# A fused two-layer kernel: y of the second batch from rounded parts, shorter expert routes, and small low parts on VectorE

## Chip, cores, metric

One core of a Trainium2 chip. The metric is device time of one execution in microseconds (us). Matrix products run on TensorE (PE), elementwise work on VectorE (DVE), ScalarE (ACT) and GpSimd (POOL); SyncE (SP) issues most transfers.

## The reference

Eight batches (b) of 128 tokens with 512 features. Two layers, each a conditional projection followed by a mixture of low-rank experts, each added to x. Cut to what matters:

```python
# layer 0: 4 experts, rank 16, top 2
c = x @ W.T + b + 2 * (x @ lora_A[slot]) @ lora_B[slot]
gates = softmax(top2(c @ Wr.T))
x1 = x + 4 * sum_e gates[e] * (c @ A0[e].T) @ B0[e].T
# layer 1: 8 experts, rank 16, top 2
y = x1 @ V[slot].T                      # V[slot]: a 512x512 matrix for each batch
gates = top2(softmax(y @ Wg.T)), normalised
out = x1 + y @ Wb.T + bb + sum_e gates[e] * (y @ A1[e].T) @ B1[e].T
```

Inputs and outputs are float32.

## The kernel before

Everything is written by hand in one block: each engine has its own list of instructions, which it works off in order, and semaphores tie the lists together. So an instruction that waits holds back all that stands behind it on its engine.

A float32 product on TensorE is made in one of two ways. *Plain*: float32 operands, one product per 128 rows of the contraction (K = 4), which shows as two records each. *Rounded parts*: both operands are split into a rounded high part (fp32r, a cast on ScalarE, names ending in h or hi) and a low part (float32 minus high part, a subtraction on VectorE or GpSimd, names ending in l or lo); three products, high times high, high times low and low times high, are summed.

*Layer 0.* A fold of W with the router and A0 is made first. Then `q0_batch` (L679) multiplies x with it for all batches, in two units: batches 0 and 1, batches 2 to 7 (`UNIT`, L109). `h0_copy` (L318), `h0_transpose` (L690), `h0T_copy` (L326) and `q0_lora` (L694) add the LoRA part of a unit. `route0` (L518) makes the gates of a unit on VectorE and multiplies them into hw0; `hw0_transpose`, `hw0T_copy` and `hw0T_low` (L545) bring it into rounded parts; `delta0_half` (L709) makes x's change on TensorE, two batches at a time, which VectorE adds to xT (`x1_early`, `x1_half`).

*Layer 1*, batch by batch: y (`y_plain` L729 or `y_product` L742), `y_copy`, `y_transpose`, a cast to yTh and a subtraction to yTl, the mix product with `[Wg; A1; Wb]` (`mix_first`, `mix_second`; plain for batch 0, rounded after that), `route1` (L609), hw1, its transposition (`hw_transpose` L759), and `add_delta0` and `low_rank` into the same banks. `finish` adds x. The loop of L889 puts y of batch b + 1 ahead of the mix of batch b, so that TensorE has work while the other engines make b's parts.

y is plain for batches 0 to 2 (`FIRST = 3`); from batch 3 on it is from rounded parts, whose casts (`x_hi`, `cond_hi`) stand in ScalarE's list and whose subtractions (`cond_lo`, `x_lo`) in VectorE's, two batches ahead. V[slot] of a batch comes into one of three buffers `cond1f`; its load waits until the buffer's last reader is done.

`route` (L482) ranks experts by pairs: a pair (e, j) counts against e where j's logit is greater, or equal with j < e.

```python
TT(r["gt"][:], lj, le, ALU.is_gt).then_inc(chain, 1)
TT(r["eq"][:], lj, le, ALU.is_equal).then_inc(chain, 1)
TT(r["low"][:], logits, r["top"][:].to_broadcast([T, nb, e]), ALU.subtract).then_inc(low_ready, 1)
TT(nar(r["eqm"][:]), nar(r["eq"][:]), lowm, ALU.mult).then_inc(chain, 1)
TT(r["ahead"][:], r["gt"][:], r["eqm"][:], ALU.add).then_inc(chain, 1)
```

The exponential of `low` is made on ScalarE meanwhile (`exp0`, `exp1`).

The low parts of the small weights (up0l, up0b, up1l and the bias's) are subtractions on GpSimd (L283 to L296), as is the part of mix1l for the first columns of the mix (L298 to L301); the rest of mix1l is one subtraction on VectorE (L629). GpSimd's part begins once hw0 of all batches is ready.

Of the kernel before, what the change touches and what calls it, by code (L numbers as in the profile page):

```python
# [5 lines left out]
def adaln_ffn_kernel(nc, xT_dram, xn_dram, head_dram, lora_dram, up0_dram, cond1_dram,  # L6
# [29 lines left out]
    with ctx:  # L36
# [12 lines left out]
        C_LOW0 = C_ID + P  # L49
        C_LOW1 = C_LOW0 + E0 * E0  # L50
        C_MINE = C_LOW1 + E1 * E1
# [4 lines left out]
        ident = head[:, C_ID:C_LOW0]  # L56
        low0 = head[:, C_LOW0:C_LOW1]
        low1 = head[:, C_LOW1:C_MINE]
# [46 lines left out]
        def route_tiles(tag, nb, e):  # L105
            return {n: sb(f"{n}{tag}", [T, nb] + s) for n, s in dict(
                lg=[e], top=[1], low=[e], ex=[e], gt=[e, e], eq=[e, e], eqm=[e, e], ahead=[e, e],
                rank=[e], w=[e], total=[1], inv=[1], gate=[e]).items()}
# [90 lines left out]
        low1_ready = sem("low1_ready")  # L199
# [8 lines left out]
        stored = [sem(f"stored{s}") for s in range(2)]  # L208

# [3 lines left out]
        def _(sp):  # L213
# [27 lines left out]
            load_x(1)  # L241
            load_x(2)
# [3 lines left out]
            sp.dma_start(up1f[:], up1_dram).then_inc(up1_in, 16)  # L246
# [20 lines left out]
        def _(pool):  # L267
# [15 lines left out]
            pool.wait_ge(pads_set, 7)  # L283
            pool.wait_ge(up0_hi, 1)
            TT(up0l[0:U0], up0f[0:U0], up0h[0:U0].bitcast(fp32), ALU.subtract).then_inc(up0_lo, 1)
            pool.wait_ge(up0_lo, 1)
            pool.wait_ge(hw0_ready, 2)
            TT(up0b[0:U0], up0f[0:U0], up0h[0:U0].bitcast(fp32), ALU.subtract).then_inc(up0b_lo, 1)
            pool.wait_ge(up0b_lo, 1)
            pool.wait_ge(up1_hi, 1)  # L290
            TT(up1l[:], up1f[:], up1h[:].bitcast(fp32), ALU.subtract).then_inc(up1_lo, 1)
            pool.wait_ge(up1_lo, 1)
            pool.wait_ge(bias1_hi, 1)
            at = slice(U0 + 32, 2 * U0)
            TT(up0b[at], biasf[at], up0b[at].bitcast(fp32), ALU.subtract).then_inc(bias1_lo, 1)
            pool.wait_ge(bias1_lo, 1)  # L296
# [10 lines left out]
        def _(act):  # L307
# [38 lines left out]
            def cond_hi(b, half):  # L346
                p = b % 2
                if half == 0:
                    act.wait_ge(cond1_in[b % 3], 16 * (b // 3 + 1))
                    if b >= FIRST + 2:  # L350
# [646 lines left out]
```

## Time and profile before

| | |
|---|---|
| median of 3 runs | 99.8 us (99.66 to 100.16) |
| profiled execution | 99.39 us |
| its span in the trace | 97.3 us |
| TensorE busy | 92.3 us (95%), 560 products |
| VectorE, ScalarE, GpSimd busy | 61.1 us (63%), 35.1 us (36%), 14.5 us (15%) |
| TensorE's granted clock | 9 of 9 tenths or more in all 40 slices |

The span runs from the first to the last instruction that the profiler records; the execution's own time has some 2 us around it. Busy time of TensorE is an upper bound of its work, since products are pipelined and their ends are modelled: the distance from one product's start to the next is the better measure. All times in the trace are in us from the span's start. The page also gives idle times ahead of a group of instructions and what ended them; idle time of an engine that nobody waits for costs nothing.

### The profile page before, as it was taken

The page shows a single profiled execution, that of the slowest core. Times are in us where ns is not written, and L with a number is a line of the kernel's source. Part 1 is how long each engine was busy: PE and PEld are TensorE (multiplying, and loading weights), DVE is VectorE, ACT ScalarE, POOL GpSimd, SP SyncE. Part 2 cuts the span into 40 slices and gives each one's busy share as a digit, 9 for nine tenths or more (in the row PEclk, how much of TensorE's full clock was granted, in tenths as well). Part 3 has the DMA queues.
Part 4 walks back from the last instruction along what each step waited for, and adds up shares of the span by engine and source line. Part 5 has one row for each costly group of instructions (what it writes and reads, how often), then busy time and mean ns, then how long its engine had stood idle before and what let it go on. Part 6 is the DMA issues. An engine that isn't in the chain of part 4 may idle for free.

```text
span 97.3 us, 1626 instructions
## 1 busy us (share of the span) xinstructions
PE 92.3 (95%) x560; PEld 77.7 (80%) x560; DVE 61.1 (63%) x194; ACT 35.1 (36%) x71; POOL 14.5 (15%) x19
## 2 busy tenths in 40 slices
PE   3999999999999999999999999999999999999960
PEld 2489899884347595699799889989988988999950
DVE  1000537460586792799995999689779784369470
ACT  4002252521198034800870582285078004130110
POOL 0770022590009930000000000000000000000000
PEclk9999999999999999999999999999999999999999
DMA  1999999999998950069955910020020020020006
GB/s 13 320 405 231 407 434 410 424 411 421 402 394 313 370 226 10 0 189 409 355 232 104 395 43 7 15 93 0 0 108 7 0 108 0 3 108 0 0 5 210
DMA packets 4909, 18.45 MB, mean 190 GB/s; under 512 B 676, under 2 KB 932, under 8 KB 3878
## 3 DMA queue, kind: packets, MB, share of 16 engines
q1 hardware_dynamic: 3604, 15.87, 43.3%
q10 hardware_dynamic: 1154, 1.97, 5.4%
q0 software_dynamic: 144, 0.52, 1.3%
q8 instruction: 4, 0.07, 0.2%
q14 instruction: 3, 0.02, 0.1%
HBM read 16.26 MB, written 2.10 MB: 189 GB/s over the span
## 4 chain that ended last, share of the span: by engine, by line
PE 77%; DVE 13%; ACT 5%; issue 1%
PE bank L811 7%; PE bank L809 7%; PE bank L810 7%; PE bank L686 7%; PE bank L738 5%; PE bank L754 5%; PE bank L669 5%; PE bank L749 4%; PE bank L674 4%; PE bank L803 3%; ACT mix1h L373 3%; PE bank L756 2%; DVE cond1l L558 2%; DVE mix1l L629 2%; PE bank L725 2%; PE bank L788 2%
## 5 line engine op out<-in xcount | busy, mean ns | idle before, releaser
L809 PE MATMUL bank<-mix1h,yTh 128*128 128x256 f32 (+1 forms) x52 | 16.2, 312 | 0.0
L811 PE MATMUL bank<-mix1h,yTl 128*128 128x256 f32 (+1 forms) x52 | 16.1, 309 | 0.0
L810 PE MATMUL bank<-mix1l,yTh 128*128 128x256 f32 (+1 forms) x52 | 16.0, 308 | 0.0
L558 DVE TENSOR_TENSOR cond1l<-cond1f,cond1h 128x1024 fp32r<-128x1024 f32 x10 | 12.1, 1219 | 1.0 <-ACT cond1h L353 0.8
L738 PE MATMUL bank<-cond1f,xT 128*128 128x512 f32 x24 | 11.3, 594 | 0.0
L353 ACT CAST cond1h<-cond1f 128x1024 fp32r<-128x1024 f32 x10 | 10.5, 1048 | 0.0
L393 ACT ACTIVATE ex<-low 128x8 f32<-128x8 f32 x8 | 1.7, 209 | 24.3 <-DVE low L500 24.3
L810 PEld LDWEIGHTS bank<-mix1l,yTh 128*128 128x128 f32 x52 | 9.8, 189 | 0.0
L809 PEld LDWEIGHTS bank<-mix1h,yTh 128*128 128x128 f32 x52 | 9.8, 189 | 0.0
L811 PEld LDWEIGHTS bank<-mix1h,yTl 128*128 128x128 f32 x52 | 9.8, 188 | 0.0
L686 PE MATMUL bank<-left,xT 128*128 128x84 f32 x64 | 7.8, 273 | 0.0
L686 PEld LDWEIGHTS bank<-left,xT 128*128 128x128 f32 x64 | 7.5, 192 | 0.1
L738 PEld LDWEIGHTS bank<-cond1f,xT 128*128 128x128 f32 x24 | 4.2, 190 | 3.5 <-issue 3.5
L606 DVE TENSOR_TENSOR yTl<-bank,yTh 128x512 fp32r<-128x512 f32 x7 | 4.8, 685 | 2.3 <-ACT yTh L385 2.3
L669 PE MATMUL bank<-warm 128*128 128x512 f32 (+1 forms) x6 | 4.5, 925 | 1.5 <-DVE warm L456 1.5
L754 PE MATMUL bank<-cond1h,x1l 128*128 128x512 f32 x20 | 5.9, 415 | 0.0
L301 POOL TENSOR_TENSOR mix1l<-mix1f,mix1h 128x784 fp32r<-128x784 f32 x2 | 4.7, 2346 | 7.3 <-DVE hw L540 7.3
L749 PE MATMUL bank<-cond1h,x1h 128*128 128x512 f32 x20 | 5.4, 393 | 0.0
L397 ACT CAST hw1Th<-bank 128x128 fp32r<-128x128 f32 x8 | 2.1, 266 | 8.9 <-PE bank L767 8.9
L385 ACT CAST yTh<-bank 128x512 fp32r<-128x512 f32 x7 | 4.1, 588 | 3.1 <-PE bank L803 3.1
L379 ACT COPY y_sb<-bank 128x512 f32<-128x512 f32 x8 | 4.7, 588 | 1.0 <-PE bank L756 0.8
L788 PE MATMUL bank<-up1h,hw1Th 128*128 128x256 f32 x16 | 4.7, 295 | 0.2 <-DVE hw1Tl L588 0.2
(110 smaller groups left out, 184.3 us busy)
## 6 DMA issues: line engine op xcount, KB each, us to landing
cond1f<-cond_dram SPq DMA_DIRECT2D x8, 1024.0 KB, 6.3
xT<-xT_dram SPq DMA_DIRECT2D x4, 512.0 KB, 8.0
xn<-xn_dram SPq DMA_DIRECT2D x4, 512.0 KB, 6.9
out_dram<-out_sb ACTq DMA_DIRECT2D x7, 256.0 KB, 2.0
mix1f<-mix_dram SPq DMA_DIRECT2D x1, 784.0 KB, 12.9
head<-head_dram SPq DMA_DIRECT2D x1, 512.0 KB, 4.2
mix1f<-mix_dram SPq DMA_DIRECT2D x1, 512.0 KB, 13.7
head<-head_dram SPq DMA_DIRECT2D x1, 392.0 KB, 3.4
```

What stands on the lines that cost most here:

```text
L353: copy(cond1h[p][:, ks], cond1f[b % 3][:, ks]).then_inc(cond1_hi, 1)
L558: TT(cond1l[p][:, ks], cond1f[b % 3][:, ks], cond1h[p][:, ks].bitcast(fp32), ALU.subtract).then_inc(cond1_lo, 1)
L606: TT(yTl[b % 2][:], yT_ps[:].rearrange("p (k t) -> p k t", k=K), yTh[b % 2][:].bitcast(fp32), ALU.subtract).then_inc(yT_lo, 1)
L669: mm(bank[5][:, 0:n], warm[:, 0:P], warm[:, 0:n], start=True, stop=True)
L686: last = mm(q0_ps[u][:, (b - UNIT[u][0]) // 2, to], xT[:, b, k], left[:, k, b // 2, at], start=k == 0 and b == UNIT[u][0], stop=False, ski ...
L738: last = mm(y_ps[b][:], xT[:, b, k], cond1f[b % 3][:, k], start=k == 0, stop=k == K - 1)
L749: mm(y_ps[b][:], x1h[p][:, k], cond1h[p][:, k], start=k == 0, stop=False)
L754: mm(y_ps[b][:], x1l[p][:, k], cond1h[p][:, k], start=False, stop=False)
L788: mm(ps, hw1Th[p][:], up1h[:, cols], start=False, stop=False, skip_group_check=True)
L809: mm(ps, yTh[b % 2][:, k], h[:, k], start=k == 0, stop=False, skip_group_check=True)
L810: mm(ps, yTh[b % 2][:, k], l[:, k], start=False, stop=False, skip_group_check=True)
L811: return mm(ps, yTl[b % 2][:, k], h[:, k], start=False, stop=k == K - 1, skip_group_check=True)
```

## The change

Three things are changed, and a few places in the lists that follow from them.

- y is plain for batches 0 and 2 only (`PLAIN`). Batch 1 comes from rounded parts, whose casts and subtractions are put into the lists of ScalarE and VectorE during layer 0. `y_product` waits for each part just ahead of the products that read it.
- `route` forms one difference per pair and compares it with a table (zero, or minus the least normal float where j < e), in place of gt, eq, eqm and their sum. With one batch at a time the maximum is negated and goes into the exponential as its bias, so `low` falls away there.
- The low parts of up0, up1 and the bias go from GpSimd to VectorE, and up0b's from GpSimd to a copy of up0l on ScalarE. The casts of up0 and up1 stand earlier in ScalarE's list, up1's load earlier in SP's.

```diff
+    PLAIN = (0, 2)
+    ROUND = [b for b in range(NB) if b not in PLAIN]
+    NTH = {b: i for i, b in enumerate(ROUND)}
...
-                if 3 <= b < FIRST + 3:
+                if b - 3 in PLAIN:
                     sp.wait_ge(y_done, b - 2)
-                elif b >= FIRST + 3:
-                    sp.wait_ge(cond1_lo, 2 * (b - 2 - FIRST))
+                elif b >= 3:
+                    sp.wait_ge(cond1_lo, 2 * (NTH[b - 3] + 1))
...
             load_x(1)
+            sp.dma_start(up1f[:], up1_dram).then_inc(up1_in, 16)
             load_x(2)
             load_x(3)
             sp.wait_ge(slots_in, 16)
             load_cond(0)
-            sp.dma_start(up1f[:], up1_dram).then_inc(up1_in, 16)
...
-            h0_copy(0)
             act.wait_ge(up0_in, 16)
             copy(up0h[:], up0f[:]).then_inc(up0_hi, 1)
+            h0_copy(0)
             h0T_copy(0)
...
             def exp1(b):
-                act.wait_ge(low1_ready, b + 1)
-                nc.scalar.activation(r1["ex"][:], r1["low"][:], ACT.Exp).then_inc(ex1_ready, 1)
+                act.wait_ge(route1_step, ROUTE1 * b + 1)
+                act.wait_ge(top1_ready, b + 1)
+                nc.scalar.activation(r1["ex"][:, 0], r1["lg"][:, 0], ACT.Exp, bias=r1["top"][:, 0]).then_inc(ex1_ready, 1)
...
             exp0(0)
-            hw0T_copy(0)
             act.wait_ge(up1_in, 16)
             copy(up1h[:], up1f[:]).then_inc(up1_hi, 1)
+            hw0T_copy(0)
             act.wait_ge(bias1_in, 32)
             copy(up0b[U0:2 * U0], biasf[U0:2 * U0]).then_inc(bias1_hi, 1)
+            act.wait_ge(up0_lo, 1)
+            copy(up0b[0:U0], up0l[0:U0]).then_inc(up0b_lo, 1)
             h0_copy(1)
+            cond_hi(1, 0)
+            cond_hi(1, 1)
+            x_hi(1)
             h0T_copy(1)
+            y_copy(0)
             exp0(1)
-            y_copy(0)
...
+            dve.wait_ge(up0_hi, 1)
+            TT(up0l[0:U0], up0f[0:U0], up0h[0:U0].bitcast(fp32), ALU.subtract).then_inc(up0_lo, 1)
...
-                TT(r["gt"][:], lj, le, ALU.is_gt).then_inc(chain, 1)
-                TT(r["eq"][:], lj, le, ALU.is_equal).then_inc(chain, 1)
+                TT(r["over"][:], lj, le, ALU.subtract).then_inc(chain, 1)
...
-                TT(nar(r["eqm"][:]), nar(r["eq"][:]), lowm, ALU.mult).then_inc(chain, 1)
-                after(4)
-                TT(r["ahead"][:], r["gt"][:], r["eqm"][:], ALU.add).then_inc(chain, 1)
+                TT(nar(r["ahead"][:]), nar(r["over"][:]), tiem, ALU.is_gt).then_inc(chain, 1)
...
             route0(0)
+            dve.wait_ge(up1_hi, 1)
+            TT(up1l[:], up1f[:], up1h[:].bitcast(fp32), ALU.subtract).then_inc(up1_lo, 1)
             hw0T_low(0)
             x1_early(0)
             x1_early(1)
+            dve.wait_ge(bias1_hi, 1)
+            at = slice(U0 + 32, 2 * U0)
+            TT(up0b[at], biasf[at], up0b[at].bitcast(fp32), ALU.subtract).then_inc(bias1_lo, 1)
+            cond_lo(1, 0)
+            cond_lo(1, 1)
+            x_lo(1)
             route0(1)
...
                 if half == 0:
-                    pe.wait_ge(y_ready, b)
-                    pe.wait_ge(x1_lo, b - FIRST + 1)
-                    pe.wait_ge(cond1_lo, 2 * (b - FIRST + 1))
+                    if b >= 2:
+                        pe.wait_ge(y_ready, b)
+                    pe.wait_ge(x1_hi, n + 1)
+                    pe.wait_ge(cond1_hi, 2 * n + 2)
                     for k in range(K):
                         mm(y_ps[b][:], x1h[p][:, k], cond1h[p][:, k], start=k == 0, stop=False)
+                    pe.wait_ge(cond1_lo, 2 * n + 1)
                     for k in range(K // 2):
                         mm(y_ps[b][:], x1h[p][:, k], cond1l[p][:, k], start=False, stop=False)
                 else:
+                    pe.wait_ge(x1_lo, n + 1)
...
-            y_plain(1, 0)
+            y_product(1, 0)
             y_transpose(0)
-            y_plain(1, 1)
+            y_product(1, 1)
```

What this makes of ScalarE's list between the first exponential and the mix casts; `h_1` is h0 of batches 2 to 7, `warm` the buffer of y's transpose of batch 0. Before:

```order
L364 ACTIVATE ex<-low 128x8
L369 CAST hw0T<-bank 128x256
L406 CAST up1h<-up1f 128x512
L408 CAST up0b<-biasf 64x512
L323 COPY h_1<-bank 128x3x16 x2
L328 COPY h0T<-bank 128x128
L364 ACTIVATE ex<-low 128x24
L379 COPY y_sb<-bank 128x512
L373 CAST mix1h<-mix1f 128x784 x2
```

With the change:

```order
L354 ACTIVATE ex<-low 128x8
L396 CAST up1h<-up1f 128x512
L359 CAST hw0T<-bank 128x256
L399 CAST up0b<-biasf 64x512
L401 COPY up0b<-up0l 64x512
L313 COPY h_1<-bank 128x3x16 x2
L343 CAST cond1h<-cond1f 128x1024 x2
L350 CAST x1h<-xT 128x512
L318 COPY h0T<-bank 128x128
L369 COPY y_sb<-bank 128x512
L354 ACTIVATE ex<-low 128x24
L363 CAST mix1h<-mix1f 128x784 x2
```

Three casts for batch 1 now stand ahead of the copy of h0T, and y's copy of batch 0 stands ahead of the second exponential.

VectorE's list from the hw0 products of batches 0 and 1 to the first exponential's reader in the second route. Before:

```order
L533 TENSOR_TENSOR hw<-bank,gate 128x128 x2
L549 TENSOR_TENSOR hw0T<-bank,hw0T 64x256
L575 TENSOR_TENSOR xT<-bank,xT 128x256 x4
L524 COPY lg<-bank 128x24
L496 TENSOR_REDUCE top<-lg 128x6
L497 TENSOR_TENSOR gt<-lg 128x96
L498 TENSOR_TENSOR eq<-lg 128x96
L500 TENSOR_TENSOR low<-lg,top 128x24
L502 TENSOR_TENSOR eqm<-eq,head 128x96
L504 TENSOR_TENSOR ahead<-gt,eqm 128x96
L506 TENSOR_REDUCE rank<-ahead 128x24
```

With the change:

```order
L535 TENSOR_TENSOR hw<-bank,gate 128x128 x2
L625 TENSOR_TENSOR up1l<-up1f,up1h 128x512
L551 TENSOR_TENSOR hw0T<-bank,hw0T 64x256
L577 TENSOR_TENSOR xT<-bank,xT 128x256 x4
L631 TENSOR_TENSOR up0b<-biasf,up0b 32x512
L560 TENSOR_TENSOR cond1l<-cond1f,cond1h 128x1024 x2
L568 TENSOR_TENSOR x1l<-xT,x1h 128x512
L526 COPY lg<-bank 128x24
L499 TENSOR_REDUCE top<-lg 128x6
L500 TENSOR_TENSOR over<-lg 128x96
L503 TENSOR_TENSOR low<-lg,top 128x24
L506 TENSOR_TENSOR ahead<-over,head 128x96
```

Five subtractions stand ahead of the second route that were not in this list before, and the route has two rows less.

A route of one batch (layer 1), before:

```order
L612 COPY lg<-bank 128x8
L496 TENSOR_REDUCE top<-lg 128x1
L497 TENSOR_TENSOR gt<-lg 128x64
L498 TENSOR_TENSOR eq<-lg 128x64
L500 TENSOR_TENSOR low<-lg,top 128x8
L502 TENSOR_TENSOR eqm<-eq,head 128x64
L504 TENSOR_TENSOR ahead<-gt,eqm 128x64
```

With the change:

```order
L613 COPY lg<-bank 128x8
L496 TENSOR_REDUCE top<-lg 128x1
L500 TENSOR_TENSOR over<-lg 128x64
L506 TENSOR_TENSOR ahead<-over,head 128x64
```

Three rows are gone, and the rest of the route stands as it was.

## Rows read from the trace of the kernel before

**Rows 1.** Chain that ended last, core 0: start us, us, what.

```profile
29.98 2.22 DVE mix1l L629
...
47.15 0.36 DVE hw L616
47.55 0.33 PE bank L767
```

**Rows 2.** Timeline of PE, 32 to 81: start us, us, engine, line, operation, tiles, shapes, count, [idle before].

```profile
32.98 0.38 PE L725 MATMUL bank<-hw0T,up0h 128*128 128x256 f32 x1 [0.24 <-DVE hw0T L549]
...
46.84 0.61 PE L751 MATMUL bank<-cond1l,x1h 128*128 128x512 f32 x2
...
48.07 0.47 PE L754 MATMUL bank<-cond1h,x1l 128*128 128x512 f32 x1
...
79.88 0.62 PE L751 MATMUL bank<-cond1l,x1h 128*128 128x512 f32 x2
...
80.80 0.48 PE L754 MATMUL bank<-cond1h,x1l 128*128 128x512 f32 x1
```

**Rows 3.** Chain again: a half of a plain y, four products of a rounded one.

```profile
36.87 1.72 PE bank L738 x4
...
71.06 0.92 PE bank L749 x4
```

**Rows 4.** Groups by line, forms apart: line, operation, tiles, shapes, count | busy us, mean ns | idle.

```profile
L558 DVE TENSOR_TENSOR cond1l<-cond1f,cond1h 128x1024 fp32r<-128x1024 f32 x10 | 12.1, 1219 | 1.0 <-ACT cond1h L353 0.8
...
L353 ACT CAST cond1h<-cond1f 128x1024 fp32r<-128x1024 f32 x10 | 10.5, 1048 | 0.0
...
L566 DVE TENSOR_TENSOR x1l<-xT,x1h 128x512 fp32r<-128x512 f32 x5 | 3.4, 683 | 0.0
...
L360 ACT CAST x1h<-xT 128x512 fp32r<-128x512 f32 x5 | 3.1, 617 | 0.9 <-issue 0.9
```

**Rows 5.** SP's timeline, and the DMA issues of 10 to 10.6 (KB, us to landing).

```profile
10.41 0.37 SPq L230 DMA_DIRECT2D cond1f<-cond_dram  x1
...
cond1f<-cond_dram SPq DMA_DIRECT2D x1, 1024.0 KB, 11.4
```

**Rows 6.** Timeline of ACT, 23 to 30.

```profile
23.07 0.27 ACT L328 COPY h0T<-bank 128x128 f32<-128x128 f32 x1 [1.56 <-PE bank L692]
26.33 0.22 ACT L364 ACTIVATE ex<-low 128x24 f32<-128x24 f32 x1 [2.99 <-DVE low L500]
...
26.92 1.59 ACT L373 CAST mix1h<-mix1f 128x784 fp32r<-128x784 f32 x2
...
28.89 1.05 ACT L373 CAST mix1h<-mix1f 128x1024 fp32r<-128x1024 f32 x1
```

**Rows 7.** Timeline of PE, at L698 of the second unit.

```profile
24.59 0.85 PE L698 MATMUL bank<-own_lora,h0T 128*128 128x408 f32 x2
```

**Rows 8.** Timeline of DVE, the route of batches 2 to 7.

```profile
25.47 0.18 DVE L524 COPY lg<-bank 128x24 f32<-128x24 f32 x1 [4.04 <-PE bank L698]
...
25.95 0.25 DVE L498 TENSOR_TENSOR eq<-lg 128x96 f32<-128x96 f32 x1
26.12 0.17 DVE L500 TENSOR_TENSOR low<-lg,top 128x24 f32<-128x24 f32 x1
26.24 0.26 DVE L502 TENSOR_TENSOR eqm<-eq,head 128x96 f32<-128x96 f32 x1
26.53 0.26 DVE L504 TENSOR_TENSOR ahead<-gt,eqm 128x96 f32<-128x96 f32 x1
```

**Rows 9.** Timeline of POOL, its two pieces of mix1l.

```profile
29.26 1.86 POOL L301 TENSOR_TENSOR mix1l<-mix1f,mix1h 128x784 fp32r<-128x784 f32 x1 [7.30 <-DVE hw L540]
...
31.09 2.83 POOL L301 TENSOR_TENSOR mix1l<-mix1f,mix1h 128x784 fp32r<-128x784 f32 x1
```

**Rows 10.** Timeline of DVE, the route of batch 1.

```profile
45.39 0.22 DVE L497 TENSOR_TENSOR gt<-lg 128x64 f32<-128x64 f32 x1
...
46.03 0.23 DVE L504 TENSOR_TENSOR ahead<-gt,eqm 128x64 f32<-128x64 f32 x1
```

More of the change, by code:

```diff
@@ L106, in route_tiles @@
             return {n: sb(f"{n}{tag}", [T, nb] + s) for n, s in dict(
-                lg=[e], top=[1], low=[e], ex=[e], gt=[e, e], eq=[e, e], eqm=[e, e], ahead=[e, e],
+                lg=[e], top=[1], low=[e], ex=[e], over=[e, e], ahead=[e, e],
                 rank=[e], w=[e], total=[1], inv=[1], gate=[e]).items()}
@@ L480, in _, with route @@
                     ALU.mult, ALU.mult).then_inc(own_ready, 1)
-            def route(r, logits, nb, e, low, chain, at, low_ready, ex_ready, b):
+            dve.wait_ge(up0_hi, 1)
+            TT(up0l[0:U0], up0f[0:U0], up0h[0:U0].bitcast(fp32), ALU.subtract).then_inc(up0_lo, 1)
+            def route(r, logits, nb, e, tie, chain, at, top_ready, ex_ready, b):
                 def after(n):
@@ L511, in route @@
                                                ).then_inc(chain, 1)
-                after(7)
+                after(4)
                 nc.vector.reduce_sum(r["total"][:].rearrange("p b a -> p (b a)"), r["w"][:], AX.X).then_inc(chain, 1)
-                after(8)
+                after(5)
                 nc.vector.reciprocal(r["inv"][:], r["total"][:]).then_inc(chain, 1)
-                after(9)
+                after(6)
             def route0(u):
-                chain = 11 * u
+                chain = 9 * u
                 b0, b1 = UNIT[u]
@@ L525, in route0 @@
                                       ).then_inc(route0_step, 1)
-                route(r0[u], r0[u]["lg"][:], nb, E0, low0, route0_step, chain + 1, low0_ready, ex0_ready, u)
+                route(r0[u], r0[u]["lg"][:], nb, E0, tie0, route0_step, chain + 1, low0_ready, ex0_ready, u)
                 nc.vector.scalar_tensor_tensor(r0[u]["gate"][:], r0[u]["w"][:], FFN0_SCALE,
@@ L529, in route0 @@
                                                ALU.mult, ALU.mult).then_inc(route0_step, 1)
-                dve.wait_ge(route0_step, chain + 11)
+                dve.wait_ge(route0_step, chain + 9)
                 for p in range(2):
@@ L552, in cond_lo @@
             def cond_lo(b, half):
-                p = b % 2
-                dve.wait_ge(cond1_hi, 2 * (b - FIRST) + half + 1)
-                if half == 0 and b >= FIRST + 2:
-                    dve.wait_ge(y_done, b - 1)
+                p = NTH[b] % 2
+                dve.wait_ge(cond1_hi, 2 * NTH[b] + half + 1)
+                if half == 0 and NTH[b] >= 2:
+                    dve.wait_ge(y_done, ROUND[NTH[b] - 2] + 1)
                 ks = slice(half * K // 2, (half + 1) * K // 2)
@@ L635, in _ @@
             for b in range(1, NB - 2):
-                if b > 1 and b + 2 >= FIRST:
+                if b > 1 and b + 2 in ROUND:
                     cond_lo(b + 2, 0)
@@ L965, with tie @@
     CA = E1 + E1 * R + D // 2
[L967 to L968 removed]
+    def tie(e):
+        least = np.float32(np.finfo(np.float32).tiny)
+        return np.tile(-least * np.tril(np.ones((e, e), np.float32), -1).reshape(1, e * e), (P, 1))
     mix = rows(np.concatenate([Wg, A1.reshape(E1 * R, D), np.asarray(L1_ffn_W_base)]))
```

98 lines of the change are left out of this document (43 added, 55 removed).

## Prediction

> **What bounds the kernel now.** I read the page's busy shares first. TensorE is busy nearly throughout, so only two things shorten the span: less work on TensorE, or a wait of TensorE that goes away. The second view is the chain that ended last. It runs through TensorE almost everywhere and leaves it for long at two places [rows 1]. At the first, ScalarE's casts of the mix weights, VectorE's subtraction that makes mix1l (2.22 us from 29.98), and the low part of hw0T behind it release the delta product of batches 2 and 3 at 32.98. At the second, VectorE works without a pause from y's low part of batch 1 to the hw of its route at 47.15, which releases a transposition at 47.55. TensorE's timeline gives what each place costs. At 32.98 it stood idle for 0.24 us [rows 2]. At 47.55 I compare one stretch with its counterpart at the last y product: from the start of L751 to that of L754 takes 48.07 - 46.84 = 1.23 us here and 80.80 - 79.88 = 0.92 us there, so 0.31 us is lost [rows 2].
>
> The third reading is what a y product costs. A plain half takes 1.72 us, so a batch 3.44 us [rows 3]. Four products of rounded parts take 0.92 us, so the twelve of a batch 2.76 us [rows 3]. Batch 1 in rounded parts takes 0.68 us of work off TensorE. The question is whether TensorE can use them.
>
> **The change, part by part.** *What y(1) in rounded parts adds.* Two casts of 1048 ns and one of about 617 ns on ScalarE, two subtractions of 1219 ns and one of 683 ns on VectorE [rows 4]; successive ones overlap by about 0.1 us. They need the second condition matrix. Its load is issued at 10.41 and lands 11.4 us later, at 21.81 [rows 5]. The change moves only up1's load, ahead of this one before and after, so the same bytes stand in front and I keep 21.81.
>
> On ScalarE the three casts stand ahead of h0T's copy, which before began at 23.07 [rows 6]. Counted from the landing: casts start about 21.88, end 22.93, 23.88 and 24.40, and h0T is ready at 24.56 (its copy takes 0.27). TensorE's L698 needs it; before, it began at 24.59 [rows 7] behind the plain product of batch 0. Now it begins near 24.73, 0.14 us later. Whatever the shorter route of batches 0 and 1 and the earlier up0 and up1 casts save before this point is swallowed here: all wait for the landing. I cost those parts at nothing; their cover is this wait.
>
> On VectorE the subtractions stand ahead of route0(1): 22.97 to 24.18, to 25.29, and x's to 25.89, so that the route's first row begins at 25.82 where it was 25.47 [rows 8]: 0.35 us late. The route then gives back its removed rows. The step from eq to low was 26.12 - 25.95 = 0.17, from eqm to ahead 26.53 - 26.24 = 0.29 [rows 8], so the gates come 0.46 us sooner after its start. Net, hw0 is ready 0.11 us earlier.
>
> *The path to 32.98.* In the route, low began 0.65 us after the start and took about as long as the 0.17 that eq's row took from it; without eq it ends at 25.82 + 0.65 = 26.47, and the exponential runs from 26.51; before from 26.33 [rows 6]. Before, y(0)'s copy came behind it and the mix casts at 26.92 [rows 6]. Now that copy stands ahead and lies in ScalarE's idle time, so the mix casts follow the exponential (0.22 us, overlapped by 0.1) at about 26.64: 0.28 us earlier. The last of them moves from 28.89 [rows 6] to 28.61, if yT(0) is there for the copy ahead of it. It is: from 24.73 TensorE needs L698's 0.85 us [rows 7], of which the next overlaps some 0.15, then six products of 0.23 to 26.8 and y(0)'s transpositions, about 0.45 (0.92 less two products [rows 2]), to 27.3. VectorE can begin mix1l at 29.69.
>
> What mix1l then takes hangs on GpSimd, which makes its own two pieces of mix1l by the same operation, with both inputs in SBUF. The first ran from 29.26 for 1.86 us, the second from 31.09 for 2.83 [rows 9]. VectorE's subtraction of 128x1024, 1219 ns elsewhere [rows 4], began at 29.98 and took 2.22 [rows 1]: it ended 1.08 us after GpSimd's first piece did, at 31.12, and GpSimd's second is stretched until about 1.7 us behind that. So I read the rows as taking turns: whoever started first runs through, and VectorE's end is GpSimd's start plus 1.86 plus 1.08. GpSimd starts when hw0 is ready, 0.11 us earlier, so the subtraction ends at 32.09 in place of 32.20 although VectorE comes 0.29 sooner, and the delta product starts **0.11 us** earlier. Bounds: this 0.11, and 0.29 if the duration did not change. TensorE itself could start no earlier than 32.98 - 0.24 - 0.11 = 32.63, 0.35 sooner.
>
> The Trainium skill (SBUF — State Buffer, "SBUF: two separate sides") has it so: for a VectorE operation with two SBUF inputs against a GpSimd one that reads SBUF, the port pair is an exclusive lock, held for the whole instruction, not a share of bandwidth. The unstretched 1.86 and the stretched 2.22 agree. By that rule the sum below is 0.42; without it, with the 2.22 us unchanged, it would be 0.60.
>
> *Where the 0.68 us go.* TensorE takes six more products after 27.3, ends y(1) near 28.7 and then waits some 0.3 us for hw0. Work is turned into waiting, since the gates and not the product end last.
>
> *The second place.* The VectorE chain to 47.15 starts from TensorE's transposition of y(1), so it moves with TensorE. Its route loses eq, low and eqm; gt began at 45.39 and ahead at 46.03, 0.64 apart [rows 10]. Now ahead follows the one subtraction after its 0.22 us and a semaphore step of about 0.03: 0.25. The route is 0.39 us shorter against 0.31 lost. I take all **0.31 us**; bounds 0.2 (if the exponential on ScalarE, which now takes its bias from the maximum, is late) and 0.35. Later routes have no wait of TensorE behind them, and at the end the last exponential stands behind the same cast of hw1T as before: nothing.
>
> *Moves costed at nothing.* The low parts of up0, up1 and the bias take at most 683 ns each on VectorE [rows 4]; the first ends as route0(0)'s logits come, the second lies between that route and hw0T's cast, the third has VectorE to itself before 22.97. If their cover is gone (a late up1), that route is late by up to 0.7 us, and the landing still ends later. The copy of up0b (0.6 us on ScalarE) ends before h0(1) is copied. The load of the fifth condition matrix now waits for low parts made by 25.3, so it starts sooner and nothing waits for it.
>
> Sum: 0.11 + 0.31 = 0.42. The profiled execution took 99.39, 0.41 below the median of 99.8; it becomes 98.97, and the median **99.4**.
>
> **The rivals.**
> - *The change does more.* If the second matrix lands half a microsecond sooner, the casts, the route and mix1l all move with it: 0.11 + 0.5 + 0.31 = 0.92, a median of 98.9; with the duration of mix1l unchanged in place of turns it is 0.60, a median of 99.2. For it: TensorE has 0.68 us less to do. Against: the order of bytes is unchanged, and so is the pair that takes turns.
> - *The first gain is lost, the second halved.* A landing 0.1 us later, and an exponential that holds up the shorter routes: 0.2, a median of 99.6. Against: the exponential can be ready some 0.4 us before it is needed. No measurable difference.
> - *Slower: ScalarE's and VectorE's queues wait for the matrix.* h0T's copy and route0(1) now stand behind the landing. From 21.81 on, every tenth later moves 32.98 by a tenth. At 0.42 later, 22.23, nothing is left; a landing 1.5 us late costs 1.5 - 0.42 = 1.08, a median of 100.9. For it: one transfer among many, 11.4 us in flight. Against: it needs another order of the transfers, and this load is issued no later.
> - *It doesn't do what it says.* The rounded product of batch 1 could itself wait for its parts on TensorE. By the times above the last part is ready at 25.89 and wanted near 27.3, so it should not; this counts into the second rival.
>
> **How the numbers follow.** About 0.5% (0.5 us) is what a measurement can tell from no change. The forecast's own case (0.15 to 0.7 sooner, 99.1 to 99.65) gets 0.50, 0.22 of it beyond the bound and 0.28 within, since 0.42 lies just inside. "Does more" gets 0.21, the lost gain 0.16, slower 0.13. Faster 0.43, same 0.44, slower 0.13. The range takes "does more" with a margin of 0.3, the lost gain, and part of the late landing: 98.6 to 100.2; the likeliest case alone is 99.1 to 99.65.
>
> **What would show it.** Right: h0T's copy behind three casts that start near 21.9; route0(1) starting near 25.8; TensorE idle ahead of the hw0 transpositions of batches 2 to 7; mix1l on VectorE ending about 1.1 us after GpSimd's first piece; the delta product of batches 2 and 3 near 32.9; no wait ahead of hw1(1)'s transposition near 47; from there to the end the same durations. Wrong: casts that start well away from 21.9, mix1l back near 1.2 us beside GpSimd, or a new wait of TensorE after 33 us.

## The result, and the profile after

| | before | with the change |
|---|---|---|
| median of 18 runs each | 99.88 us (99.40 to 100.51) | 99.23 us (98.40 to 99.95) |
| ratio | | 0.9915 [0.9892, 0.9937] |
| profiled execution, span | 99.39, 97.3 | 98.61, 96.5 |

The kernel is faster by 0.85% (0.63 to 1.08%), which the runs tell from no change. The median of 99.23 lies in the range, and in the likeliest case's own (99.1 to 99.65). But the gain that the ratio gives, 0.85 us, is twice the 0.42 of the sum. That ratio leaves out three runs of the changed kernel (99.88, 99.89 and 99.95 us) that count as slow though their granted clock is 1.0; by the medians of all runs the gain is 0.65 us.

The page of the changed kernel has TensorE at 91.1 us where it had 92.3, on four products more:

```profile
PE 91.1 (94%) x564; PEld 78.3 (81%) x564; DVE 62.6 (65%) x172; ACT 38.9 (40%) x75; POOL 9.4 (10%) x15
```

The start of an execution wanders: the first q0 product of batches 0 and 1 begins at 10.96 in the profile of before, at 11.07 here, and between 10.96 and 11.73 over all fourteen profiles of this study. So I count distances from it, and down to the last low-rank product (TensorE's timelines, the first two lines of the kernel before, the other two of the changed one):

```profile
10.96 1.99 PE L686 MATMUL bank<-left,xT 128*128 128x84 f32 x16
...
94.09 0.28 PE L790 MATMUL bank<-up1h,hw1Tl 128*128 128x256 f32 x1
```
```profile
11.07 1.99 PE L695 MATMUL bank<-left,xT 128*128 128x84 f32 x16 [0.36 <-issue]
...
93.25 0.28 PE L802 MATMUL bank<-up1h,hw1Tl 128*128 128x256 f32 x1
```

To the delta product of batches 2 and 3 it is 22.02 before and 32.35 - 11.07 = 21.28 now: 0.74 us less. From there to the last low-rank product it is 61.11 before and 60.90 now. Of that 0.21, the second place gives 0.31 and the end takes 0.10 back. Together 0.74 + 0.31 - 0.10 = 0.95, less 0.11 for the later start: the 0.84 by which the last low-rank product comes earlier.

TensorE's timeline of the changed kernel (start us, us, engine, line, operation, tiles, shapes, count, idle before), lines that answer to [rows 2, 7]:

```profile
24.47 0.85 PE L707 MATMUL bank<-own_lora,h0T 128*128 128x408 f32 x2
...
27.90 0.63 PE L768 MATMUL bank<-cond1l,x1h 128*128 128x512 f32 x2
28.61 0.87 PE L714 MATMUL bank<-head,hw 128*128 128x128 f32 x6
29.32 2.80 PE L828 MATMUL bank<-mix1f,warm 128*128 128x392 f32 x8
32.35 0.39 PE L734 MATMUL bank<-hw0T,up0h 128*128 128x256 f32 x1 [0.23 <-DVE hw0T L551]
32.58 0.28 PE L735 MATMUL bank<-hw0T,up0l 128*128 128x256 f32 x1
...
46.20 0.62 PE L761 MATMUL bank<-cond1l,x1h 128*128 128x512 f32 x2
46.66 0.27 PE L779 MATMUL bank<-head,hw 128*128 128x128 f32 x1
...
47.12 1.17 PE L765 MATMUL bank<-cond1h,x1l 128*128 128x512 f32 x4
```

At the second place, L761 to L765 takes 47.12 - 46.20 = 0.92 us, the value of the undisturbed counterpart in [rows 2]: the loss is gone. At the first place TensorE still waits 0.23 us for the same tile, but earlier. This idle time is counted from a modelled end and is too small: from the first of the eight mix products to the second delta product it is 32.58 - 29.32 = 3.26 us here and 33.21 - 29.94 = 3.27 in the kernel before, against 2.75 in e6 and e11 below, where hw0T comes sooner. So about 0.5 us is lost at this place, before and after. Ahead of it a new wait has appeared, for the hw0 transposition. Its weight loads stand idle for 0.52 us, but the products lose less: from L768 to L714 it is 28.61 - 27.90 = 0.71 us, where the same two products take 0.46 further on (48.14 to 48.60), so 0.25 us. The timeline of the weight loads:

```profile
28.61 0.64 PEld L714 LDWEIGHTS bank<-head,hw 128*128 128x128 f32 x6 [0.52 <-DVE hw L542]
```

ScalarE's timeline, which answers to [rows 6]:

```profile
21.08 0.30 ACT L313 COPY h<-bank 128x48 f32<-128x48 f32 x2 [1.34 <-PE bank L695]
21.27 2.00 ACT L343 CAST cond1h<-cond1f 128x1024 fp32r<-128x1024 f32 x2
...
23.68 0.28 ACT L318 COPY h0T<-bank 128x128 f32<-128x128 f32 x1
...
26.04 0.22 ACT L354 ACTIVATE ex<-low 128x24 f32<-128x24 f32 x1 [0.79 <-DVE low L503]
...
28.13 1.05 ACT L363 CAST mix1h<-mix1f 128x1024 fp32r<-128x1024 f32 x1
```

The casts of batch 1 start at 21.27 with no wait, right behind h0's copy. The matrix was already there, as SP's and the DMA view show, which answer to [rows 5]: issued at 10.25, landed 10.9 us later, at 21.15 (the view gives the flight to 0.1 us).

```profile
10.25 0.37 SPq L234 DMA_DIRECT2D cond1f<-cond_dram  x1
```
```profile
cond1f<-cond_dram SPq DMA_DIRECT2D x1, 1024.0 KB, 10.9
```

VectorE's timeline, for [rows 1, 8, 10]:

```profile
25.35 0.18 DVE L526 COPY lg<-bank 128x24 f32<-128x24 f32 x1
...
25.83 0.18 DVE L503 TENSOR_TENSOR low<-lg,top 128x24 f32<-128x24 f32 x1
25.95 0.26 DVE L506 TENSOR_TENSOR ahead<-over,head 128x96 f32<-128x96 f32 x1
...
29.21 2.36 DVE L638 TENSOR_TENSOR mix1l<-mix1f,mix1h 128x1024 fp32r<-128x1024 f32 x1 [0.65 <-ACT mix1h L363]
...
44.76 0.21 DVE L500 TENSOR_TENSOR over<-lg 128x64 f32<-128x64 f32 x1
45.01 0.23 DVE L506 TENSOR_TENSOR ahead<-over,head 128x64 f32<-128x64 f32 x1
```

And GpSimd's first piece, for [rows 9]:

```profile
28.64 1.85 POOL L291 TENSOR_TENSOR mix1l<-mix1f,mix1h 128x784 fp32r<-128x784 f32 x1 [22.04 <-DVE hw L542]
```

VectorE's mix1l ends at 29.21 + 2.36 = 31.57, which is 1.08 us after GpSimd's 28.64 + 1.85 = 30.49: the same distance as in [rows 1, 9].

### The profile page after: what moved, and what is told of

It reads as the page before. It is cut to its first block, busy times and chain, and to the rows that moved or that the text cites. A ratio compares the mean times of both kernels' runs of the same rounds, so it can differ in the third digit from the quotient of the medians.

```text
span 96.5 us, 1620 instructions
## 1 busy us (share of the span) xinstructions
PE 91.1 (94%) x564; PEld 78.3 (81%) x564; DVE 62.6 (65%) x172; ACT 38.9 (40%) x75; POOL 9.4 (10%) x15
## 4 chain that ended last, share of the span: by engine, by line
PE 86%; DVE 6%; ACT 4%; issue 1%
PE bank L821 8%; PE bank L823 8%; PE bank L822 8%; PE bank L745 7%; PE bank L695 7%; PE bank L765 5%; PE bank L758 5%; PE bank L678 4%; PE bank L683 4%; PE bank L815 3%; ACT mix1h L363 3%; PE bank L734 3%; DVE mix1l L638 2%; PE bank L761 2%; PE bank L768 2%; PE bank L800 2%
## 5 line engine op out<-in xcount | busy, mean ns | idle before, releaser
L560 DVE TENSOR_TENSOR cond1l<-cond1f,cond1h 128x1024 fp32r<-128x1024 f32 x12 | 14.5, 1222 | 2.2 <-ACT cond1h L343 2.2
L343 ACT CAST cond1h<-cond1f 128x1024 fp32r<-128x1024 f32 x12 | 12.5, 1049 | 0.0
L384 ACT ACTIVATE ex<-lg,top 128x8 f32<-128x8 f32 x8 | 2.4, 302 | 22.4 <-DVE top L496 22.4
L745 PE MATMUL bank<-cond1f,xT 128*128 128x512 f32 x16 | 7.5, 595 | 0.0
L765 PE MATMUL bank<-cond1h,x1l 128*128 128x512 f32 x24 | 7.0, 415 | 0.0
L758 PE MATMUL bank<-cond1h,x1h 128*128 128x512 f32 x24 | 6.8, 406 | 0.0
L590 DVE TENSOR_TENSOR hw1Tl<-bank,hw1Th 128x128 fp32r<-128x128 f32 x8 | 2.3, 285 | 4.8 <-ACT hw1Th L388 4.8
```

Of the source, the lines that this page charges most:

```text
L343: copy(cond1h[p][:, ks], cond1f[b % 3][:, ks]).then_inc(cond1_hi, 1)
L560: TT(cond1l[p][:, ks], cond1f[b % 3][:, ks], cond1h[p][:, ks].bitcast(fp32), ALU.subtract).then_inc(cond1_lo, 1)
L745: last = mm(y_ps[b][:], xT[:, b, k], cond1f[b % 3][:, k], start=k == 0, stop=k == K - 1)
L758: mm(y_ps[b][:], x1h[p][:, k], cond1h[p][:, k], start=k == 0, stop=False)
L765: mm(y_ps[b][:], x1l[p][:, k], cond1h[p][:, k], start=False, stop=False)
```

## Experiments

Four things were open. Which part of the change brings the 0.74 us: the shorter routes, or y(1) in rounded parts? Did the matrix land sooner because up1's load was moved? Is the turn-taking of VectorE and GpSimd at mix1l a price that can be avoided? And what does it cost if the matrix is late? The table has every profile of the study; the sections below lean on it. "Landing" is that of the second condition matrix; landing and delta product are counted from the first q0 product (us), and the last column runs from the delta product to the last low-rank product.

| kernel | landing | delta product | delta to last |
|---|---|---|---|
| before | 10.85 | 22.02 | 61.11 |
| after | 10.08 | 21.28 | 60.90 |
| e10 (after again) | 10.03 | 21.27 | 60.89 |
| e1 (y(1) plain) | 9.81 | 21.31 | 61.18 |
| e9 (before, short routes) | 10.85 | 21.36 | 60.83 |
| e2 (old routes) | 10.07 | 21.99 | 61.11 |
| e7 (before, up1 early) | 10.01 | 22.02 | 61.12 |
| e3 (up1 late) | 9.86 | 21.30 | 60.93 |
| e8 (low parts on GpSimd) | 9.41 | 22.31 | 60.97 |
| e13 (matrix issued late) | 11.95 | 22.93 | 60.90 |
| e4 (GpSimd behind) | 11.62 | 21.89 | 61.09 |
| e12 (end alone) | 10.17 | 21.28 | 60.18 |
| e6 (both) | 10.11 | 20.59 | 60.38 |
| e11 (both, y(1) plain) | 11.05 | 20.95 | 60.49 |

**The changed kernel with y(1) plain.** The casts and subtractions of batch 1 are gone.

```diff
-    PLAIN = (0, 2)
+    PLAIN = (0, 1, 2)
...
-            cond_hi(1, 0)
-            cond_hi(1, 1)
-            x_hi(1)
...
-            cond_lo(1, 0)
-            cond_lo(1, 1)
-            x_lo(1)
...
-            y_product(1, 0)
+            y_plain(1, 0)
             y_transpose(0)
-            y_product(1, 1)
+            y_plain(1, 1)
```

> The changed kernel with y of batch 1 plain again (short routes and moved low parts kept). Theory: the rounded product is worth only what TensorE's own work adds once the gates are early, because hw0 and mix1l end just behind it. TensorE then does 0.68 us more, of which about 0.25 was idle ahead of hw0's transpositions and 0.23 ahead of the delta product of batches 2 and 3: that product starts 0.2 to 0.4 us later than in the changed kernel (32.35), near 32.7, and the run is 0.2 to 0.4 us longer. Rival A: the gates end last anyway, no difference (under 0.1 us). Rival B: the whole 0.68 us is lost. Rival C: without the three casts ahead of h0T the route starts earlier and the run is shorter.

Measured: 99.19 us, ratio 0.9928 [0.9900, 0.9957]. The delta product comes 21.31 us after the start, against 21.28 and 21.27 of the two profiles of the changed kernel. The 0.68 us of TensorE work that batch 1 saves in rounded parts are worth 0.03 there, as the expectation's rival A has it. (Its last column holds a single stall of 0.29 us of VectorE ahead of the last hw, which of the others only e11's profile has, with 0.30; without it, 60.89.)

**The kernel before with the short routes alone.** The body of `route` and its use of the maximum as bias, as in the change; nothing else.

```diff
-                TT(r["gt"][:], lj, le, ALU.is_gt).then_inc(chain, 1)
-                TT(r["eq"][:], lj, le, ALU.is_equal).then_inc(chain, 1)
+                TT(r["over"][:], lj, le, ALU.subtract).then_inc(chain, 1)
...
-                TT(nar(r["eqm"][:]), nar(r["eq"][:]), lowm, ALU.mult).then_inc(chain, 1)
-                after(4)
-                TT(r["ahead"][:], r["gt"][:], r["eqm"][:], ALU.add).then_inc(chain, 1)
+                TT(nar(r["ahead"][:]), nar(r["over"][:]), tiem, ALU.is_gt).then_inc(chain, 1)
```

> The kernel before with the short routes alone (y of batches 0 to 2 plain, low parts on GpSimd, loads as before). Theory: the gates are 0.46 us earlier, but TensorE's plain y of batch 1 ends at 29.15 and stands in front of hw0's transpositions: the delta product of batches 2 and 3 starts 0.2 to 0.3 us earlier (near 32.7), the wait at 47.55 of 0.31 us is gone, the end loses 0.1: 0.4 to 0.5 us shorter than before. Rival: the routes give all of the change (0.65 to 0.8 us), the rounded y of batch 1 nothing.

Measured: 99.15 us, 0.9903 [0.9868, 0.9939], the whole gain, which was the rival. It has 21.36 to the delta product although its matrix landed at 10.85, as late as in the kernel before; with y(1) plain nothing on ScalarE or VectorE waits for that landing. The stall at hw1(1) is gone as well (0.92 us between the two marks).

**The changed kernel with the old routes.** The same lines the other way round, and the exponential reads `low` again.

> The changed kernel with the old routes (gt, eq, low, eqm, ahead; exponential of low without a bias). Theory: hw0 of batches 2 to 7 0.46 us later, so GpSimd's part of mix1l, the end of VectorE's part and the delta product of batches 2 and 3 0.4 to 0.5 us later; the wait of 0.3 us ahead of the transposition of hw1 of batch 1 is back; at the end 0.1 us is won back since the exponential is 0.09 us shorter. Sum 0.6 to 0.7 us longer, about the kernel before. Rival: the shorter routes matter at one of the two places only, 0.3 us.

Measured: 100.11 us, 1.0016 [0.9992, 1.0040]: nothing is left. Both places are back. The delta product is at 21.99, and TensorE's timeline has the stall of [rows 2] again (48.30 - 47.06 = 1.24):

```profile
47.06 0.61 PE L757 MATMUL bank<-cond1l,x1h 128*128 128x512 f32 x2
47.78 0.33 PE L775 MATMUL bank<-head,hw 128*128 128x128 f32 x1
...
48.30 1.17 PE L761 MATMUL bank<-cond1h,x1l 128*128 128x512 f32 x4
```

So routes without the rest give all of it, and the rest without the routes nothing. The timeline of all engines of the same run shows the link between route and delta product: VectorE starts mix1l 0.28 us after GpSimd, and now takes 2.65 us for it, to end at 32.43, again 1.08 after GpSimd's first piece (29.50 and 1.85 of the two pieces' 4.64).

```profile
29.50 4.64 POOL L291 TENSOR_TENSOR mix1l<-mix1f,mix1h 128x784 fp32r<-128x784 f32 x2 [22.91 <-DVE hw L538]
29.78 2.65 DVE L634 TENSOR_TENSOR mix1l<-mix1f,mix1h 128x1024 fp32r<-128x1024 f32 x1 [0.36 <-ACT mix1h L363]
```

What counts is when hw0, the route's last row, is ready, since that starts GpSimd. From the first q0 product GpSimd starts at 18.30 in the kernel before and 18.28 here, at 17.57 in the changed kernel and 17.64 in e9: 0.7 us, as at the delta product. A first part of it is there already at the start of own_lora's product with h0T: 13.63 and 13.65 with the old routes, 13.40 and 13.43 with the short ones.

**The order of up1's load**, moved alone in the kernel before (e7), and moved back in the changed one, with its cast and its low part (e3).

```diff
             load_x(1)
+            sp.dma_start(up1f[:], up1_dram).then_inc(up1_in, 16)
             load_x(2)
             load_x(3)
             sp.wait_ge(slots_in, 16)
             load_cond(0)
-            sp.dma_start(up1f[:], up1_dram).then_inc(up1_in, 16)
```

> The kernel before with up1's load issued right behind the second pair of x, as in the change, and nothing else. It shows whether the second condition matrix lands sooner by the order of the loads: then near 21.15 in place of 21.81. If landings only scatter from execution to execution, it stays near 21.8 or falls anywhere between. The time is that of the kernel before within 0.2 us, since y of batch 1 needs that matrix only at 25 in it.

> The changed kernel with up1's load, cast and low part at their old places in the three lists. If the order of the loads sets when the second condition matrix lands, it lands near 21.8 in place of 21.15; its casts, route0(1) and the delta product of batches 2 and 3 then start 0.5 to 0.65 us later (28.56 becomes about 29.1 for hw0; 32.35 about 32.9). If landings scatter, there is no such step between this kernel and the changed one.

Measured: one run each, 99.98 us (e7) and 99.11 (e3). Neither distance moved with the load: 22.02 as before, 21.30 as after. The landing was 10.01 and 9.86, both sooner than in the kernel before, whichever order. So the earlier landing in the changed kernel's profile isn't the work of that move. Over the thirteen profiles other than the next one's, landings lie between 9.4 and 11.6. What sets them stays open.

**The matrix issued late.** Its load goes behind that of the first mix weights.

```diff
-            load_cond(1)
             load_mix(0)
+            load_cond(1)
             load_mix(1)
```

> The changed kernel with the load of the second condition matrix issued behind the first part of the mix weights (784 KB). Theory of the exposure: it lands about 2 us later (near 23.3), h0T's copy and the second route wait behind its casts, the distance from q0 to the delta product grows from 21.3 by 1.3 to 1.8 us, and the run by about as much. Rival: TensorE's idle time ahead of hw0's transpositions absorbs it, under 0.5 us.

Measured: 101.43 us (100.53 to 102.23 over four runs), 1.0179 [1.0121, 1.0237]: slower than both kernels. Each of the four is above the longest run of the kernel before, 100.48; without the longest of them, whose mean granted clock was 0.978, the median is 101.11. The timeline shows the rival "queues wait for the matrix" at work, and TensorE standing for h0T:

```profile
23.33 1.99 ACT L343 CAST cond1h<-cond1f 128x1024 fp32r<-128x1024 f32 x2 [1.67 <-DMA cond1f<-cond_dram]
24.41 2.36 DVE L560 TENSOR_TENSOR cond1l<-cond1f,cond1h 128x1024 fp32r<-128x1024 f32 x2 [2.10 <-ACT cond1h L343]
...
26.15 0.92 PE L707 MATMUL bank<-own_lora,h0T 128*128 128x408 f32 x2 [1.24 <-ACT h0T L318]
```

The matrix landed 1.9 us later from the start than in e10, and the delta product came 1.66 us later (22.93 against 21.27). From landing to L707 it is 26.15 - 23.30 = 2.85 us. L707 begins at 13.40 where TensorE itself sets it, so a landing up to about 13.40 - 2.85 = 10.55 costs nothing there. VectorE's path is the tighter one. Its subtractions end, and the first row of the second route starts, 27.29 - 23.30 = 3.99 us after the landing (3.97 in e4):

```profile
27.29 0.18 DVE L526 COPY lg<-bank 128x24 f32<-128x24 f32 x1
```

In the changed kernel that row starts at 25.35 - 11.07 = 14.28. So a landing after about 14.28 - 3.99 = 10.29 costs time, a tenth for each tenth, and 11.95 - 10.29 = 1.66 is the whole delay. Four of the thirteen landings of the other kernels in the table lie beyond 10.29, though only in e4 does anything wait for them.

**GpSimd's pieces behind VectorE's mix1l.** One wait more on GpSimd.

```diff
             pool.wait_ge(hw0_ready, 6)
+            pool.wait_ge(mix1_lo[1], 1)
             for c in range(2):
```

> The changed kernel, GpSimd's two pieces of mix1l made to wait until VectorE's piece is done. Theory (turns at a shared port): VectorE's piece takes 1.2 us in place of 2.36 and ends near 30.4; the low part of hw0T follows at once, TensorE no longer stands idle ahead of the delta product of batches 2 and 3 (0.23 us), which starts near 32.1; GpSimd's pieces take 1.86 us each and end near 34.2, long before they are read at 41.7. Run 0.2 us shorter. Rival: the 2.36 us come from something else (write-back of ScalarE's cast, TensorE's reads) and stay, no gain.

Measured: 98.90 us (98.60 to 100.02), 0.9911 [0.9883, 0.9939]. The interval is that of the changed kernel, so the time alone shows no gain. The profiled execution was its slowest, at 100.02, and its matrix had landed late (11.62): ScalarE's casts waited 1.33 us for it and L708 0.90 for h0T. Within it, VectorE's mix1l took 1.22 us and GpSimd's two pieces 3.67 together, so the turn-taking itself is gone. What it is worth is read from the next pairs.

**The low parts of up0, up1 and the bias on GpSimd again**, in the changed kernel's order (three subtractions ahead of GpSimd's mix1l, and gone from VectorE's list).

```diff
-            TT(up1l[:], up1f[:], up1h[:].bitcast(fp32), ALU.subtract).then_inc(up1_lo, 1)
...
+            pool.wait_ge(up1_hi, 1)
+            TT(up1l[:], up1f[:], up1h[:].bitcast(fp32), ALU.subtract).then_inc(up1_lo, 1)
```

> The changed kernel with the low parts of up0, up1 and the bias made on GpSimd again (the copy to up0b stays on ScalarE). Theory: no difference in the span beyond 0.1 us; GpSimd's 1.3 us each lie in idle time, and route0(0) starts some 0.1 us earlier without the subtraction ahead of it, which the wait for the second condition matrix swallows. Rival: GpSimd's pieces stretch VectorE's subtractions for the rounded y of batch 1 (two inputs in SBUF) and delay the second route by up to 1 us.

Measured: one run, 100.35 us, with the delta product at 22.31, 1.03 later, where no difference was expected. The cast of up1, which stands earlier in the change, lets GpSimd's up1l start just as VectorE forms the first route's gates. The timeline around it:

```profile
17.35 1.26 POOL L292 TENSOR_TENSOR up1l<-up1f,up1h 128x512 fp32r<-128x512 f32 x1 [3.67 <-ACT up1h L407]
17.44 1.20 DVE L537 SCALAR_TENSOR_TENSOR gate<-w,inv 128x8 f32<-128x8 f32 x1
18.67 0.49 DVE L543 TENSOR_TENSOR hw<-bank,gate 128x128 f32<-128x128 f32 x2
19.22 0.44 PE L717 MATMUL bank<-head,hw 128*128 128x128 f32 x2 [0.72 <-DVE hw L543]
```

A gate of eight numbers a row, 0.17 us in the changed kernel, took 1.20, and TensorE waited 0.72 us for what follows. So the move to VectorE does something after all: without it the earlier cast of up1 costs about 1 us in this profile.

**The changed kernel again** (no edit), on the same chip as e11, e12 and e13.

> The changed kernel once more, beside the next three. From the start of the first q0 product to the delta product of batches 2 and 3: 21.28 us in its first profile, 22.02 in the kernel before. If the landing of the second condition matrix scatters, this execution's distance is 21.3 where the matrix is there before h0 of batches 2 to 7 is copied, and longer by what it is late where not.

Measured: 98.85 us, 0.9904 [0.9871, 0.9937], and the last two distances of the first profile of this kernel to 0.01 us.

**The end.** The last exponential goes ahead of the cast of hw1T(6) on ScalarE, and the transposition of hw1(7) ahead of the delta and low-rank products of batch 6 on TensorE.

```diff
-            hwT_hi(NB - 2)
             exp1(NB - 1)
+            hwT_hi(NB - 2)
             hwT_hi(NB - 1)
...
             mix_second(NB - 1)
+            hw_transpose(NB - 1)
             add_delta0(NB - 2)
             low_rank(NB - 2)
-            hw_transpose(NB - 1)
```

> The changed kernel with the two moves at the end alone (exponential of the last batch ahead of hw1T's cast of batch 6; transposition of hw1 of batch 7 ahead of the products that finish batch 6), GpSimd as in the change. Theory: the wait of VectorE for that exponential (1.10 us) and TensorE's waits ahead of the last two low-rank products go: 0.4 to 0.6 us shorter than the changed kernel; the rest up to the 2.1% of the version with both comes from GpSimd behind VectorE (0.6 to 0.7). Rival: the end gives all of it.

Measured: 98.28 us, 0.9859 [0.9816, 0.9901]. From delta product to last product it is 60.18 in place of 60.90. In the changed kernel's timeline VectorE waits at the end for the last exponential:

```profile
89.01 0.27 ACT L388 CAST hw1Th<-bank 128x128 fp32r<-128x128 f32 x1 [2.78 <-PE bank L779]
...
89.17 0.30 ACT L384 ACTIVATE ex<-lg,top 128x8 f32<-128x8 f32 x1
...
89.58 0.17 DVE L512 SCALAR_TENSOR_TENSOR w<-rank,ex 128x8 f32<-128x8 f32 x1 [1.10 <-ACT ex L384]
```

With the order changed the last exponential stands 1.4 us earlier and VectorE's row 1.2, without a wait on VectorE:

```profile
87.78 0.30 ACT L384 ACTIVATE ex<-lg,top 128x8 f32<-128x8 f32 x1 [1.69 <-DVE top L496]
...
88.36 0.17 DVE L512 SCALAR_TENSOR_TENSOR w<-rank,ex 128x8 f32<-128x8 f32 x1
```

**Both: the end, and GpSimd behind VectorE** (e6), and the same with y(1) plain (e11).

> The changed kernel with three moves: GpSimd's mix1l behind VectorE's piece, the exponential of the last batch ahead of the cast of hw1T of batch 6 on ScalarE, the transposition of hw1 of batch 7 on TensorE ahead of the two products that finish batch 6. Theory: 0.23 at the delta product, 0.1 to 0.15 at the last but one low-rank product, 0.35 to 0.4 ahead of the last one: 0.6 to 0.8 us shorter than the changed kernel, about 98.5. Rival: the last chain finds another end, such as VectorE's final additions, and gives 0.3 at most.

> The version with GpSimd behind VectorE and the shorter end, but y of batch 1 plain. Theory: in the changed kernel the rounded y of batch 1 was worth nothing because mix1l ended behind it; with GpSimd out of the way TensorE's own work decides, so the plain product costs again: distance from q0 to the delta product 21.0 to 21.3 in place of 20.59, run 0.4 to 0.6 us longer than the version with the rounded product. Rival: the gates decide in both, and there is no difference (under 0.15).

Measured: e6 97.76 us, 0.9787 [0.9756, 0.9818], the best of the study, faster than the kernel before by 2.1%; e11 98.35 us, 0.9840 [0.9801, 0.9878]. The timeline of e6 at the first place:

```profile
29.19 1.23 DVE L639 TENSOR_TENSOR mix1l<-mix1f,mix1h 128x1024 fp32r<-128x1024 f32 x1 [0.65 <-ACT mix1h L364]
...
29.31 2.80 PE L829 MATMUL bank<-mix1f,warm 128*128 128x392 f32 x8
...
30.57 1.85 POOL L292 TENSOR_TENSOR mix1l<-mix1f,mix1h 128x784 fp32r<-128x784 f32 x1 [23.95 <-DVE mix1l L639]
...
31.64 0.58 PE L735 MATMUL bank<-hw0T,up0h 128*128 128x256 f32 x1
...
32.06 0.28 PE L736 MATMUL bank<-hw0T,up0l 128*128 128x256 f32 x1
```

The delta product is at 20.59, which is 0.69 sooner than in e12, the same kernel without the wait on GpSimd. But 0.20 of this is only where the record of that product starts: here it follows the plain mix products without an idle time, and the next product comes 32.06 - 31.64 = 0.42 us after it, in the changed kernel 32.58 - 32.35 = 0.23. From the second product on the gain is 0.49 us, and at the last product it is 81.46 - 80.97 = 0.49. The same 0.20 is in the delta products of e4 and e11 and comes back in their last column. The times of e6 and e12 are 0.52 apart, but their intervals touch, and they come from different chips. With GpSimd out of the way y(1) in rounded parts does pay: 20.95 plain (e11) against 20.59, 0.36 us, and 98.35 against 97.76, again with intervals that overlap and from two chips.

## Why the prediction was right or wrong

*The chain and its two places: right.* The first wait moved forward as a whole, the second is gone, and nothing else gained. The prediction took the idle 0.24 us for all that TensorE loses at the first place. By the starts of the products it is 0.5 us, so the bound of 0.35 that it drew from the idle time was too tight. The routes carry it, as e9 and e2 show from both sides.

*The landing of the second matrix: the step that failed.* The prediction kept 21.81 because the order of bytes ahead of it is unchanged, and concluded of the shorter route of batches 0 and 1 and of the earlier casts that what they save "before this point is swallowed here: all wait for the landing". In the profile it landed at 21.15, just as h0's copy ended, and nothing waited for it. L707 then began behind TensorE's own product of batch 0, at 24.47 in place of the forecast 24.73. From the first q0 product that is 13.40 against 13.63, so the 0.23 that the first, shorter route saves came through. The second route started at 25.35, not at 25.82; those 0.47, on top of the 0.11 of the sum, make 0.58 of the 0.63 us by which the delta product came earlier in the trace. That is the mechanism of the rival "does more" (0.92, a median of 98.9), and near its numbers: 0.95 us in the profiles from the first q0 product to the last product, 0.85 by the ratio, 0.65 by the medians. In the changed kernel this hangs on a landing that nothing in the change made earlier (e7, e3), so there the surplus over the sum is luck. For the landing that it assumed, the sum was near: by e13's 10.29, a landing at 10.85 would have cost 0.56 us and left (an estimate) 0.74 - 0.56 + 0.31 - 0.10 = 0.39, where the sum has 0.11 + 0.31 = 0.42. The reason given for 21.81 did not hold either way. The order is unchanged, yet the landing wanders by some 2 us from profile to profile (e7, e3, e9, e4), so one trace's value is a sample and not a constant of the program.

*The second route's 0.46 and the place at 47.55: right.* From lg to ahead it is 25.95 - 25.35 = 0.60 us, where it was 26.53 - 25.47 = 1.06 [rows 8]: 0.46 less. In layer 1 ahead follows over after 0.25, as worked out, and the 0.31 lost at hw1(1) is gone to the hundredth.

*Turns at the port: right.* VectorE's mix1l again ends 1.08 us after GpSimd's first piece, in the changed kernel and in e2, whether it takes 2.36 or 2.65 us. Had the duration of 2.22 been kept, it would have ended at 31.43, not 31.57. With GpSimd behind it, it takes 1.23, and TensorE goes on 0.49 us sooner (e6 against e12). The rule that the prediction named from the Trainium skill (SBUF — State Buffer, "SBUF: two separate sides"), an exclusive lock for the whole instruction, agrees with all of these rows.

*The 0.68 us turned into waiting: right.* TensorE loses 0.25 us ahead of hw0's transposition, where some 0.3 was forecast. Against e1 the transposition starts 0.44 us sooner (17.54 and 17.98 from the first q0 product), and nearly all of that is waited for mix1l and the low part of hw0T: y(1) in rounded parts brings 0.03 us at the delta product. It pays only once mix1l no longer hangs on GpSimd.

*The end, costed at nothing: wrong by 0.10 us.* The last exponential stands behind the same cast as before, but it has become longer, 302 ns where it was 209. Two groups by line, forms apart, first of the kernel before, then of the changed one (count | busy us, mean ns | idle):

```profile
L393 ACT ACTIVATE ex<-low 128x8 f32<-128x8 f32 x8 | 1.7, 209 | 24.3 <-DVE low L500 24.3
```
```profile
L384 ACT ACTIVATE ex<-lg,top 128x8 f32<-128x8 f32 x8 | 2.4, 302 | 22.4 <-DVE top L496 22.4
```

These 93 ns lie on the last chain. The Trainium skill has the figure (ScalarE: Activation LUTs, "What ACT_TABLE_LOAD costs"): a per-partition pointer operand as bias adds about 93 ns to an activation. The rows agree; reading it would have given this term. The timelines show that it is the whole of the 0.10. From the start of the last exponential to VectorE's row that reads it, 0.31 us (90.11 to 90.42) became 0.41 (89.17 to 89.58). From the cast ahead of it 0.16 us passed before and now, and from VectorE's row to the last product 3.67. e12 shows that the order there is worth far more, 0.72 us for its two moves together.

*The moves costed at nothing: right, and not by luck alone.* e3 and e7 find nothing in the order of up1's load. e8 shows that the low parts must not stay on GpSimd once up1's cast is early.

*The rival "Slower: ScalarE's and VectorE's queues wait for the matrix": real, but not in this profile.* Its price per late landing is shown by e13 (+1.66 us at the delta product), and by accident in e4's profile. The changed kernel is open to this and the kernel before with short routes alone (e9) is not. The landing from which nothing is left was put at 22.23, which is 22.23 - 10.96 = 11.27 after the start. The runs give nearly the same: the harm begins near 10.29, and 0.95 us later, at 11.24 (an estimate), the gain is used up. The profiles of the changed kernel landed only some 0.2 us ahead of 10.29 (10.08 and 10.03). Its runs spread wider (98.40 to 99.95) than those of the kernel before (99.40 to 100.51), and late landings would do that; it isn't shown, since only a profile tells when the matrix came.

## What to carry to other kernels

Shorten the chain that releases the waiting engine, not the busiest engine's work: four short rows off two routes gave 0.7 us, and 0.68 us of TensorE work removed gave nothing until another wait behind it was taken away. Take the landing of a transfer from several profiles, as a spread, before you let queues wait for it; a move that needs the matrix early makes the kernel hang on that spread. When two engines share a port, look at the order in which they come: one semaphore wait on the engine that can be late gave 0.49 us. And price a wait of TensorE by the starts of its products: the idle time of 0.23 us on the page stood for a loss of 0.5.

## What the runs showed of the hardware

- A tiny VectorE operation can be held up beside GpSimd for as long as a large one: 128x8 with two SBUF inputs went from 0.17 to 1.20 us while GpSimd's 1.26 us subtraction ran (e8). In e6 `ahead`, 128x64, took 1.06 us where it takes 0.23, as GpSimd's cast of hw0T ran for 1.03 us from 34.30.
- An exponential of 128x8 with a per-partition bias takes 302 ns, without it 209.
- The same 1 MB load is in flight for 11.4 us in the profile of the kernel before, for 10.9 in that of the changed one, and for 10.9 to 13.2 over the thirteen profiles other than e13's. It lands between 9.4 and 11.6 us after the first q0 product.
